# A two-layer image network on eight cores: tail of the mixer stage, with its norms, transforms and stores arranged anew

## The chip, the cores and the metric

One Trainium2 chip; the kernel runs on all 8 cores, each with its own images and no exchange between them. The metric is the device time in microseconds of the slowest core. Engines: TensorE (PE), VectorE (DVE), ScalarE (ACT), GpSimd (POOL), SyncE (SP).

## The reference

Two layers, each a spatial part and a part on tokens, in fp32. The input is x of shape (2, 32, 128, 128).

```python
def _inorm(x, g, b):                       # over one image
    return (x - mean) * rsqrt(var + 1e-5) * g + b
# layer 0, spatial: attention over 32 Fourier heads, then the mixer
attention = _inorm(projd + xa, norm_g[1], norm_b[1])
an = _inorm(attention, norm_g[2], norm_b[2])
m = _fno_layer(an, wM0, wM0s, bM0s, (H, W), (norm_g[3], norm_b[3]), act=True)
m = _fno_layer(m, wM1, wM1s, bM1s, (H, W), (norm_g[4], norm_b[4]), act=False)
output = _inorm(m, norm_g[5], norm_b[5]) + attention
# x = x + output; tokens: a spectral filter over 4096 (or 16384) positions
t = t + stu(_ln_t(t))                      # FFT convolution with 16 filters, then matrices
# layer 1: x = x + resample_conv(_ln_c(x)); t = t + experts(_ln_t(t))
```

`_fno_layer` is a spectral convolution (the low 32x32 modes times a weight) plus a skip `ws*x + bs`, with an image norm between them and, in the first of the two, a gelu behind.

## The kernel before

Each core holds 32 images of 128 x 128 (`NI`), which are the whole time axis of one batch entry, and owns 8 of them (`OWN`) in the end. Code is written engine by engine: each engine has its own instruction stream in program order, and semaphores join them. A stage ends with a barrier of all engines. The order of work around the change is set by hand, by slot numbers.

The stages, by their place in the profile: spectrum, attention, mix and project up to 225 us; **mixer** (`stage_mixer`, L1410) from 225 to 397 us; **filter** (`stage_stu_filter`, L2186) from 397 to about 600; then resampling and experts.

The mixer runs two spectral convolutions (`CONVS` = 16 steps: 8 steps of 4 images each, twice) as a pipeline of slots `t`. TensorE does rows (slot t), spectrum (t-1), inverse columns (t-2) and inverse rows (t-3) of one step; ScalarE copies between them and applies the gelu; VectorE multiplies by the weights (`multiply`), takes statistics (`stats`, bn_stats), and combines results. `at(t, offset)` gives the part j of 8 images whose turn it is: 2j + offset = t.

A norm of a part (`PartNorm`) is a chain over four engines: `squares` on VectorE; `moments`, two matmuls with ones on TensorE; `fold`, PSUM to SBUF on VectorE; `variance` on GpSimd, six operations on 128 x 8 numbers, each linked by a semaphore to the next where they depend; `find_root` on ScalarE; `invert` on VectorE; `finish` on GpSimd (a Newton step, the gain, and a bias). n4 and n5 are the norms of the first and the second convolution, n6 the norm of the mixer's output, `ln` (`RowNorm`) the norm of the tokens. `first` is the pair of norms before the mixer. In the trace all of them are called `s_n_...`; n4's tiles are named s6_n3, n5's s6_n4, n6's s6_n5 and ln's s6_n0 in the instruction order.

Behind n5 comes `join` (m += scale * f, with its statistics: n6's input), then n6, then `residual` (adds to the image and takes the row norm's statistics), then `ln`, then `tokens` (the normed images, written to `un`). Their slots are 2j + 15 for join, 16 and 17 for n6, 18 for residual, 19 and 20 for ln, 21 for tokens.

The tail, per part j: SyncE stores the tokens to `u_d` (L1470) and loads them back as `blocks` (L1477, two DMAs). ScalarE and VectorE split a block of 64 x 2048 into a high and a low half (`block_highs` L1704, L1625). TensorE transforms it in four groups of three matmuls of 512 columns into four PSUM banks. ScalarE copies the four banks to `xt` (L1712) and issues four stores of 256 KB to `xt_d` from its own queue (`store_spectra`, L1717). When a part is stored, SyncE loads its first eight rows as `x_first` (L1486). There are two buffers each of `ub` and `xt`. The filter stage then loads filter tiles from `g_d` (L2230), splits two of them (`take` L2301 on ScalarE, `low` L2337 on VectorE), splits `x_first` in four pieces (L2307, L2344) and starts its products.

## Time and profile before

| | us |
|---|---|
| median of 3 runs | 750.01 (748.78 to 753.91) |
| the profiled execution | 750.62 |
| its span on the slowest core (core 3) | 748.8 |
| spans of the 8 cores | 734.4 to 748.8 |
| busy on core 3: PE, DVE, ACT, POOL | 546.4, 494.3, 367.6, 206.9 |
| HBM | 56.17 MB read, 14.40 MB written |

The profile is one execution; the span of a core goes from its first to its last instruction, and the time of the execution is a little more. All times in the text count from the start of core 3's span. Busy time is an average over stages; the windows, which give it for stretches of time, tell more. In a timeline row, the bracket says how long the engine had been idle and what ended that.

### The profile page before, as it was taken

What the parts mean: (1) busy time and instruction counts of PE and PEld (TensorE: products, weight loads), DVE (VectorE), ACT (ScalarE), POOL (GpSimd) and SP (SyncE); (2) the same over time, 40 slices, a digit from 0 to 9 for tenths busy, and PEclk for the clock granted to TensorE, in tenths of its full rate; (3) what the DMA queues carried; (4) which work ended last, traced back from release to release, by engine and by line L of the source; (5) the groups of instructions that cost most, each with busy time, mean ns of one, the idle gap of its engine ahead of it and who ended that gap; (6) DMA issues with size and microseconds to landing.
All of it is one profiled execution on the core that took longest, in us unless ns stands there. A gap on an engine that the chain in (4) does not pass through costs nothing. (4 is left out here: it accounts for less than half of the span.)

```text
span 748.8 us, 9392 instructions; the slowest of 8 cores (734.4 to 748.8 us)
## 1 busy us (share of the span) xinstructions
PE 546.4 (73%) x2943; PEld 409.4 (55%) x2943; DVE 494.3 (66%) x1272; ACT 367.6 (49%) x804; POOL 206.9 (28%) x395
## 2 busy tenths in 40 slices
PE   0774637992846877730653999999999974999885
PEld 0542312220515756520433899999999963777663
DVE  5979797994644677687514887878878815322168
ACT  0344124331836768615544787877878722221043
POOL 0485477872465144466200000000000000000006
PEclk9997586997858889955556999999999975999967
DMA  6795484277830000003774535344253161000000
GB/s 174 207 272 181 97 185 101 57 171 131 234 85 2 1 1 1 1 1 96 187 189 125 170 96 161 99 129 131 90 143 115 46 127 43 1 0 1 0 1 28
DMA packets 78324, 72.64 MB, mean 97 GB/s; under 512 B 12049, under 2 KB 73425, under 8 KB 76354
## 3 DMA queue, kind: packets, MB, share of 16 engines
q1 hardware_dynamic: 72498, 65.15, 32.7%
q10 hardware_dynamic: 5200, 4.79, 2.8%
q0 software_dynamic: 576, 2.10, 1.0%
q8 instruction: 24, 0.39, 0.2%
q14 instruction: 26, 0.21, 0.1%
HBM read 56.17 MB, written 14.40 MB: 94 GB/s over the span
## 5 line engine op out<-in xcount | busy, mean ns | idle before, releaser
L2353 DVE TENSOR_TENSOR s_w_low<-s_psw,s_w_high 128x288 fp32r<-128x288 f32 (+1 forms) x256 | 106.3, 447 | 18.6 <-ACT s_w_high L2317 18.1
L2317 ACT ACTIVATE s_w_high<-s_psw 128x288 fp32r<-128x288 f32 (+1 forms) x256 | 100.9, 406 | 27.4 <-PE s_psw L155 26.2
L153 PE MATMUL s_psw<-s_t_high,s_x_high 128*128 128x288 f32 (+1 forms) x256 | 75.8, 296 | 18.7 <-DVE s_x_low L2344 18.5
L2337 DVE TENSOR_TENSOR s_t_low<-s_t_low,s_t_high 128x306 fp32r<-128x306 f32 (+1 forms) x128 | 59.1, 462 | 35.4 <-ACT s_t_high L2301 35.3
L154 PE MATMUL s_psw<-s_t_high,s_x_low 128*128 128x288 f32 (+1 forms) x256 | 75.3, 294 | 0.0
L155 PE MATMUL s_psw<-s_t_low,s_x_high 128*128 128x288 f32 (+1 forms) x256 | 75.1, 293 | 0.0
L2466 POOL MEMSET stu_me_low<- 128x24 f32 x4 | 0.3, 122 | 264.7 <-POOLq L2194 264.7
L2301 ACT ACTIVATE s_t_high<-s_t_low 128x306 fp32r<-128x306 f32 (+1 forms) x128 | 57.3, 448 | 25.1 <-DMA s_t_low<-g_d 15.2
L153 PEld LDWEIGHTS s_psw<-s_t_high,s_x_high 128*128 128x128 f32 x256 | 48.8, 191 | 25.6 <-DVE s_t_low L2337 20.3
L154 PEld LDWEIGHTS s_psw<-s_t_high,s_x_low 128*128 128x128 f32 x256 | 48.8, 190 | 5.3
L155 PEld LDWEIGHTS s_psw<-s_t_low,s_x_high 128*128 128x128 f32 x256 | 48.8, 191 | 0.0
L1500 DVE BATCH_NORM_STATS2 st<-s_f 128x6 f32<-128x128 f32 x96 | 20.4, 276 | 19.5 <-ACT s_f L1666 19.5
L1771 PEld LDWEIGHTS s_psa<-s_rows,s_xg 128*128 128x128 f32 x128 | 18.8, 222 | 22.1 <-ACT s_xg L1690 13.5
L1771 PE MATMUL s_psa<-s_rows,s_xg 128*128 128x128 f32 x128 | 20.6, 315 | 14.0 <-ACT s_xg L1690 9.5
L2749 POOL TENSOR_TENSOR s_part_b<-s_kept,s_g 128x512 f32<-128x512 f32 x2 | 3.0, 1512 | 100.5 <-DVE s_g L2677 100.5
L153 PE MATMUL s_acc<-s_w_high,stu_me_high 128*128 128x512 f32 x72 | 28.4, 395 | 0.8 <-DVE s_w_low L2353 0.8
L154 PE MATMUL s_acc<-s_w_high,stu_me_low 128*128 128x512 f32 x72 | 28.4, 395 | 0.0
L155 PE MATMUL s_acc<-s_w_low,stu_me_high 128*128 128x512 f32 x72 | 28.4, 395 | 0.0
L153 PE MATMUL s_acc<-s_w_high,stu_mo_high 128*128 128x512 f32 x68 | 26.8, 394 | 0.0
L154 PE MATMUL s_acc<-s_w_high,stu_mo_low 128*128 128x512 f32 x68 | 26.8, 394 | 0.0
L155 PE MATMUL s_acc<-s_w_low,stu_mo_high 128*128 128x512 f32 x68 | 26.8, 393 | 0.0
L1037 PE MATMUL s_psz<-s_y,prob_t 128*32 128x512 f32 x160 | 25.2, 637 | 1.4 <-DVE s_y L988 1.1
(454 smaller groups left out, 1515.4 us busy)
## 6 DMA issues: line engine op xcount, KB each, us to landing
s_t_low<-g_d SPq DMA_DIRECT2D x96, 153.0 KB
s_t_low<-g_d SPq DMA_DIRECT2D x32, 136.0 KB
xt_d<-xa ACTq DMA_DIRECT2D x16, 256.0 KB, 4.1
s_mload<-in_M_phi_plus SPq DMA_DIRECT2D x6, 512.0 KB, 8.5
s_mload<-in_M_phi_minus SPq DMA_DIRECT2D x6, 512.0 KB, 8.1
s_x_low<-xt_d SPq DMA_DIRECT2D x3, 1024.0 KB, 8.7
g_d<-big SPq DMA_DIRECT2D x2, 1120.0 KB, 7.1
...
```

Source lines behind the costliest of these rows:

```text
L153: matmul(out, lhs[0], rhs[0], start=start, stop=False)
L154: matmul(out, lhs[1], rhs[0], start=False, stop=False)
L155: return matmul(out, lhs[0], rhs[1], start=False, stop=stop)
L1037: mm = pe.matmul(psz[at:at + T, nh, :], w[:, oc, :], product(n, j)[:, 512 * h:512 * h + 512], start=(oc == 0 and j < 2), stop=(oc == OCS - ...
L1500: ins = v.bn_stats(st[:, one, :], x[:, one, :])
L1771: mm = pe.matmul(ps_a[:, t % 2, j, :], xg[:, t % 2, j, :], rows[:, :], start=True, stop=True)
L2301: act.activation(tf[0][:, m % RING, 0:width], raw[:, m % RING, 0:width], ACT.Copy).then_inc(t_high, 1)
L2317: act.activation(spread(w[0], n, q, s), bank(n, q, s), ACT.Copy).then_inc(w_high, 1)
L2337: v.tensor_tensor(tf[1][:, m % RING, 0:width], raw[:, m % RING, 0:width], tf[0][:, m % RING, 0:width].bitcast(F32), ALU.subtract).then_inc ...
L2353: v.tensor_tensor(spread(w[1], n, q, s), bank(n, q, s), spread(w[0], n, q, s).bitcast(F32), ALU.subtract)\
L2466: p.memset(t[..., edge].bitcast(F32), 0.0).then_inc(padded, 1)
L2749: p.tensor_tensor(part_b[:, j, :, :], kept[:, j, 1, :, :], g1[:, j, 4:8].unsqueeze(2).broadcast_to([128, 4, HW]), ALU.mult)\
```

## The change

It has five parts. (1) Image norms: VectorE's fold now computes the second moment and the square of the mean (four operations, one wait on itself, for one); GpSimd's variance keeps two of its six operations; the gain is multiplied into the constants of the Newton step (`norm_step`, made once at the start), so a finish has one operation less; n6 computes a bias for part 0 alone, the only one that is read. The row norm's variance takes four operations and a mean for eight in all, one of them unlinked. (2) The slots: join from 2j + 15 to 2j + 14, and from the head of its slot to its end; n6, residual and ln one slot sooner; tokens, transform and copies too. (3) The split, the transform and the copies go in four pieces of 512 columns with a semaphore count each. (4) The spectra are stored by SyncE, in eight DMAs a part (rows 0 to 7 first, then 8 to 31), with two semaphores; part 0's stand ahead of the last tokens' store. The stage waits for all stores at its end, and x_first is loaded as soon as the first eight rows are there. The own images are copied (`own`) in slot 20 instead of 30. (5) The filter stage splits x_first ahead of its first two tiles.

```diff
@@ ValueTables / stage_spectrum, once at the start
+        self.norm_step = self.sb("norm_step", [128, 2, 6])
+            p.wait_ge(norm_loaded, 32)
+            p.tensor_scalar(k.norm_step[:, 0, :], k.norm_g[:, :], -0.5, None, ALU.mult)
+            p.tensor_scalar(k.norm_step[:, 1, :], k.norm_g[:, :], 1.5, None, ALU.mult)
@@ PartNorm.fold (VectorE) and PartNorm.variance (GpSimd)
-        v.tensor_copy(self.m3[:, self.part(j), :], self.sums(j).rearrange("p (i c) -> p i c", c=3)).then_inc(self.folded, 1)
+        g, sums = self.part(j), self.sums(j).rearrange("p (i c) -> p i c", c=3)
+        sq, mean2, m2 = (sums[:, :, c] for c in range(3))
+        v.tensor_copy(self.e[:, g], sq)
+        v.tensor_scalar(self.mean[:, g], mean2, 0.5, None, ALU.mult).then_inc(self.kept, 1)
+        v.wait_ge(self.kept, j + 1)
+        v.scalar_tensor_tensor(out=self.e[:, g], in0=m2, scalar=1.0 / HW, in1=self.e[:, g], op0=ALU.mult, op1=ALU.add)
+        v.scalar_tensor_tensor(out=self.y[:, g], in0=self.mean[:, g], scalar=1.0, in1=self.mean[:, g],
+                               op0=ALU.mult, op1=ALU.mult).then_inc(self.folded, 1)
...
-        p.tensor_scalar(self.e[:, g], m2, 1.0 / HW, None, ALU.mult)
-        link(p.tensor_scalar(self.mean[:, g], mean2, 0.5, None, ALU.mult))
-        p.tensor_tensor(self.y[:, g], self.mean[:, g], self.mean[:, g], ALU.mult)
-        link(p.tensor_tensor(self.e[:, g], self.e[:, g], sq, ALU.add))
         link(p.tensor_tensor(self.e[:, g], self.e[:, g], self.y[:, g], ALU.subtract))
         p.tensor_scalar(self.veps[:, g], self.e[:, g], 0.0, 1e-5, ALU.max, ALU.add).then_inc(self.var_ready, 1)
@@ newton, finish
-        link(p.tensor_scalar(self.y[:, g], self.y[:, g], -0.5, 1.5, ALU.mult, ALU.add))
+        link(p.tensor_scalar(self.y[:, g], self.y[:, g], step[0], step[1], ALU.mult, ALU.add))
...
-        ins = p.tensor_scalar(self.scale[:, g], self.scale[:, g], self.gain, None, ALU.mult)
@@ RowNorm.variance (finish takes over the two halves: -0.125 and 1.5 in newton, -0.5 for the bias)
+        p.tensor_tensor(self.y[:, g], *half(2), ALU.add)
         link(p.tensor_tensor(self.e[:, g], *half(1), ALU.subtract))
-        link(p.tensor_tensor(self.y[:, g], *half(2), ALU.add))
+        p.tensor_scalar(self.y[:, g], self.y[:, g], 4.0 / HW, 4e-5, ALU.mult, ALU.add)
         link(p.tensor_tensor(self.e[:, g], self.e[:, g], self.e[:, g], ALU.mult))
-        link(p.tensor_scalar(self.e[:, g], self.e[:, g], 0.25, None, ALU.mult))
-        link(p.tensor_scalar(self.y[:, g], self.y[:, g], 1.0 / HW, 1e-5, ALU.mult, ALU.add))
...
-        link(p.tensor_scalar(self.mean[:, g], self.mean[:, g], 0.5, None, ALU.mult))
@@ stage_mixer, SyncE
+            def store_spectra(j, first, last, stored):
+                u, n = j % 2, last - first
+                sp.wait_ge(x_copied, 4 * j + 4)
+                for h in range(2):
+                    for c in range(2):
+                        row = 2 * NQ * h + NQ * c + first
+                        sp.dma_start(sub(a["xt_d"], (((2 * j + c) * HB + HB // 2 * h) * NQ + first) * ROW, [[ROW, n], [NQ * ROW, HB // 2], [1, ROW]]),
+                                     xt[u][row:row + n, :].rearrange("q (p f) -> q p f", f=ROW)).then_inc(stored[u], 16)
+            def load_first(j):
+                sp.wait_ge(xf_stored[j % 2], 64 * (j // 2 + 1))
...
             for j in range(PARTS):
+                if j == PARTS - 1:
+                    store_spectra(0, 0, QG, xf_stored)
+                    store_spectra(0, QG, NQ, x_stored)
                 store_tokens(j)
                 load_blocks(j)
-            for j in range(PARTS):
-                sp.wait_ge(x_stored[j % 2], 64 * (j // 2 + 1))
...
+            for j in range(1, PARTS):
+                store_spectra(j, 0, QG, xf_stored)
+                store_spectra(j, QG, NQ, x_stored)
+                load_first(j - 1)
+            load_first(PARTS - 1)
+            for u in range(2):
+                sp.wait_ge(x_stored[u], 128)
@@ stage_mixer, VectorE: offsets (and join from 15, ahead of the statistics, to 14, behind attend)
-                for norm, offset in ((n4, 5), (n5, 13), (n6, 16)):
+                for norm, offset in ((n4, 5), (n5, 13), (n6, 15)):
...
+                    for n in range(4):
+                        v.wait_ge(ub_high, 4 * j + n + 1)
+                        v.tensor_tensor(low[:, chunk(n)], blocks[j][:, chunk(n)], high[:, chunk(n)].bitcast(F32), ALU.subtract)\
+                         .then_inc(ub_ready, 1)
@@ GpSimd: n6 computes its bias for part 0 alone
-                for norm, offset, shifted in ((n4, 6, True), (n5, 14, False), (n6, 17, True)):
+                for norm, offset, shifted in ((n4, 6, PARTS), (n5, 14, 0), (n6, 16, 1)):
@@ ScalarE
+                for n in range(4):
+                    if j >= 2:
+                        s_.wait_ge(dft_done, 4 * (j - 2) + n + 1)
+                    s_.activation(ub[j % 2][0][:, chunk(n)], blocks[j][:, chunk(n)], ACT.Copy).then_inc(ub_high, 1)
...
-                        s_.dma_start(sub(a["xt_d"], ((2 * j + c) * HB + HB // 2 * h) * NQ * ROW, [[ROW, NQ], [NQ * ROW, HB // 2], [1, ROW]]),
...
-                if t == CONVS + 14:
+                if t == CONVS + 4:
@@ TensorE
+                        pe.wait_ge(ub_ready, 4 * j + n + 1)
@@ stage_stu_filter, ScalarE (VectorE's low(0, 0) and low(0, 1) move in the same way)
-            take(0, 0)
-            take(0, 1)
             act.wait_ge(stu.x_first_loaded, 16 * SEGS)
             for part_ in FIRST_PARTS:
                 act.activation(xs[0][:, 0, part_, :, :], stu.x_first[:, part_, :, :], ACT.Copy).then_inc(first_high, 1)
+            take(0, 0)
+            take(0, 1)
```

SyncE's queue at the mixer's end, from the store of the third part's tokens. Before:

```order
L1470 DMA u_d<-s6_bs 128x8x128
L1477 DMA s6_m<-u_d 32x2048 x2
L1470 DMA u_d<-s6_z 128x8x128
L1477 DMA s6_m<-u_d 32x2048 x2
L1486 DMA stu_x_first<-xt_d 32x2048 x4
```

After:

```order
L1493 DMA xt_d<-xa 8x8x256 x4
L1493 DMA xt_d<-xa 24x8x256 x4
L1476 DMA u_d<-s6_z 128x8x128
L1483 DMA s6_m<-u_d 32x2048 x2
L1493 DMA xt_d<-xa 8x8x256 x4
L1493 DMA xt_d<-xa 24x8x256 x4
L1498 DMA stu_x_first<-xt_d 32x2048
L1493 DMA xt_d<-xa 8x8x256 x4
L1493 DMA xt_d<-xa 24x8x256 x4
L1498 DMA stu_x_first<-xt_d 32x2048
L1493 DMA xt_d<-xa 8x8x256 x4
L1493 DMA xt_d<-xa 24x8x256 x4
```

The eight rows of x4 are 32 stores; ScalarE's queue had 16. The first eight stand ahead of the last tokens (`u_d<-s6_z`) and of their load (`s6_m<-u_d`).

VectorE from the fold of n5's part 3 (s6_n4) and n6's part 2 (s6_n5) to n6's part 3. Before:

```order
L1114 COPY s6_n4_m3<-s6_psm 128x24
L1135 RECIPROCAL s6_n5_inv<-s6_n5_root 128x8
L1540 SCALAR_TENSOR_TENSOR s6_f<-s6_f,s6_n4_scale,s6_m 128x128 x8
L1500 BN_STATS st<-s6_f 128x6 x8
L1094 SCALAR_TENSOR_TENSOR st<-st 128x16
L1114 COPY s6_n5_m3<-s6_psd 128x24
L1135 RECIPROCAL s6_n4_inv<-s6_n4_root 128x8
L1135 RECIPROCAL s6_n0_inv<-s6_n0_root 128x8
L1552 SCALAR_TENSOR_TENSOR acts<-s6_f,s6_n5_scale,acts 128x128 x8
L1500 BN_STATS st<-acts 128x6 x8
L1135 RECIPROCAL s6_n5_inv<-s6_n5_root 128x8
L1540 SCALAR_TENSOR_TENSOR s6_f<-s6_f,s6_n4_scale,s6_m 128x128 x8
```

After:

```order
L1124 SCALAR_TENSOR_TENSOR s6_n4_y<-s6_n4_mean 128x8
L1120 COPY s6_n5_e<-s6_psd 128x8
L1121 TENSOR_SCALAR s6_n5_mean<-s6_psd 128x8
L1123 SCALAR_TENSOR_TENSOR s6_n5_e<-s6_psd,s6_n5_e 128x8
L1124 SCALAR_TENSOR_TENSOR s6_n5_y<-s6_n5_mean 128x8
L1143 RECIPROCAL s6_n0_inv<-s6_n0_root 128x8
L1578 SCALAR_TENSOR_TENSOR acts<-s6_f,s6_n5_scale,acts 128x128 x8
L1526 BN_STATS st<-acts 128x6 x8
L1143 RECIPROCAL s6_n4_inv<-s6_n4_root 128x8
L1143 RECIPROCAL s6_n5_inv<-s6_n5_root 128x8
L1566 SCALAR_TENSOR_TENSOR s6_f<-s6_f,s6_n4_scale,s6_m 128x128 x8
L1526 BN_STATS st<-s6_f 128x6 x8
```

Before, join of part 2 (s6_f<-s6_f,s6_n4_scale) stands between the two folds; after, both folds stand together (the first row is the end of n5's, which has four like the next) and the join of part 3 comes at the end of the next slot, behind residual (acts<-s6_f) and its statistics.

GpSimd in slot 20 of the new order and in slot 21 of the old one, around the row variance (s6_n0, from st) of part 1. Before:

```order
L1140 TENSOR_TENSOR s6_n0_y<-s6_n0_inv 128x8
L1141 TENSOR_TENSOR s6_n0_y<-s6_n0_y,s6_n0_veps 128x8
L1142 TENSOR_SCALAR s6_n0_y<-s6_n0_y 128x8
L1143 TENSOR_TENSOR s6_n0_scale<-s6_n0_y,s6_n0_inv 128x8
L1178 TENSOR_TENSOR s6_n0_y<-s6_n0_mean,s6_n0_scale 128x8
L1179 TENSOR_SCALAR s6_n0_bias<-s6_n0_y 128x8
L1165 TENSOR_TENSOR s6_n0_e<-st 128x8
L1166 TENSOR_TENSOR s6_n0_y<-st 128x8
L1167 TENSOR_TENSOR s6_n0_e<-s6_n0_e 128x8
L1168 TENSOR_SCALAR s6_n0_e<-s6_n0_e 128x8
L1169 TENSOR_SCALAR s6_n0_y<-s6_n0_y 128x8
L1170 TENSOR_TENSOR s6_n0_veps<-s6_n0_e,s6_n0_y 128x8
```

After:

```order
L1173 TENSOR_TENSOR s6_n0_y<-st 128x8
L1174 TENSOR_TENSOR s6_n0_e<-st 128x8
L1175 TENSOR_SCALAR s6_n0_y<-s6_n0_y 128x8
L1176 TENSOR_TENSOR s6_n0_e<-s6_n0_e 128x8
L1177 TENSOR_TENSOR s6_n0_veps<-s6_n0_e,s6_n0_y 128x8
L1178 TENSOR_TENSOR s6_n0_mean<-st 128x8
L1148 TENSOR_TENSOR s6_n4_y<-s6_n4_inv 128x8
L1149 TENSOR_TENSOR s6_n4_y<-s6_n4_y,s6_n4_veps 128x8
L1150 TENSOR_SCALAR s6_n4_y<-s6_n4_y,norm_step 128x8
L1151 TENSOR_TENSOR s6_n4_scale<-s6_n4_y,s6_n4_inv 128x8
L1148 TENSOR_TENSOR s6_n5_y<-s6_n5_inv 128x8
L1149 TENSOR_TENSOR s6_n5_y<-s6_n5_y,s6_n5_veps 128x8
```

Before, the variance of the row norm follows a row finish, and n5's scale (s6_n4_scale) of part 3 was made ahead of both; after, it is made behind the row variance (s6_n4_y, s6_n4_scale), and n6's scale behind it.

## Rows read from the trace of the kernel before

**Rows 1.** Windows: us, busy PE, PEld, DVE, ACT, POOL, then PEclk, DMA share, GB/s

```profile
320.00:340.00 20.00, 5.36 (x15) 3.21 (x14) 17.21 (x83) 2.24 (x7) 12.43 (x57) 0.50 0.00 1
340.00:360.00 20.00, 2.18 (x7) 1.89 (x8) 13.18 (x51) 11.76 (x28) 13.35 (x54) 0.50 0.48 130
380.00:400.00 20.00, 5.46 (x12) 3.77 (x12) 0.81 (x1) 4.79 (x13) 0.00 (x0) 0.50 0.60 147
```

**Rows 2.** Timelines around n4's variance of part 1, GpSimd, VectorE, ScalarE

```profile
266.89 1.05 POOL L1121 TENSOR_SCALAR s_n_e<-s_n_m 128x8 f32<-128x8 f32 x1 [8.45 <-DVE s_n_m L1114]
...
268.39 1.35 POOL L1124 TENSOR_TENSOR s_n_e<-s_n_e,s_n_m 128x8 f32<-128x8 f32 x1
...
270.11 0.26 POOL L1126 TENSOR_SCALAR s_n_veps<-s_n_e 128x8 f32<-128x8 f32 x1
...
266.73 1.12 DVE L1532 SCALAR_TENSOR_TENSOR s_f<-s_f,s_n_scale,s_m 128x128 f32<-128x128 f32 x4
...
270.40 0.21 ACT L1131 ACTIVATE s_n_root<-s_n_veps 128x8 f32<-128x8 f32 x1 [3.34 <-POOL s_n_veps L1126]
```

**Rows 3.** Timelines, GpSimd's gain operation and VectorE's wait for the second half's norm

```profile
222.00 0.33 POOL L1216 TENSOR_SCALAR s_n_as<-s_n_as,norm_g 128x16 f32<-128x16 f32 x1
...
239.44 4.22 DVE L1508 TENSOR_SCALAR s_xg<-xa,s_n_cs,s_n_cb 128x128 f32<-128x128 f32 x2 [3.42 <-POOL s_n_cb L1221]
```

**Rows 4.** Timelines in the last slots, VectorE's waits and GpSimd's row variance

```profile
344.05 0.18 DVE L1114 COPY s_n_m<-s_psd 128x24 f32<-128x24 f32 x1 [1.14 <-PE s_psd L1109]
...
352.76 2.21 DVE L1552 SCALAR_TENSOR_TENSOR acts<-s_f,s_n_scale,acts 128x128 f32<-128x128 f32 x8 [1.48 <-POOL s_n_bias L1154]
...
348.38 0.21 POOL L1165 TENSOR_TENSOR s_n_e<-st 128x8 f32<-128x8 f32 x1 [0.65 <-DVE st L1500]
...
350.60 0.20 POOL L1140 TENSOR_TENSOR s_n_y<-s_n_inv 128x8 f32<-128x8 f32 x1
```

**Rows 5.** Timelines of the tail, ScalarE and SyncE; last, the block loads' landing

```profile
364.36 0.60 ACT L1712 ACTIVATE xa<-s_psa 128x512 f32<-128x512 f32 x1 [0.51 <-PE s_psa L155]
364.99 4.05 ACTq L1717 DMA_DIRECT2D xt_d<-xa  x4
369.14 1.91 ACT L1704 ACTIVATE s_ub_high<-s_m 64x2048 fp32r<-64x2048 f32 x1 [4.18 <-PE s_psd L155]
...
388.48 3.59 ACTq L1717 DMA_DIRECT2D xt_d<-xa  x4
...
364.71 0.38 SPq L1470 DMA_DIRECT2D u_d<-s_z  x1
369.10 1.61 SPq L1477 DMA_DIRECT2D s_m<-u_d  x2
...
395.27 0.30 SPq L1486 DMA_DIRECT2D stu_x_first<-xt_d  x1
397.14 1.36 SPq L2230 DMA_DIRECT2D s_t_low<-g_d  x2
...
DMA to landing us min/median/max: 3.1/4.0/5.2
```

**Rows 6.** Windows: a token store, part 3's stores, filter loads alone

```profile
343.40:346.60 3.20, 0.61 (x3) 0.49 (x3) 2.34 (x10) 0.34 (x3) 2.53 (x12) 0.50 0.54 164
388.40:395.20 6.80, 0.00 (x0) 0.00 (x0) 0.00 (x0) 0.05 (x1) 0.00 (x0) 0.50 0.72 184
397.20:402.40 5.20, 0.00 (x0) 0.00 (x0) 0.00 (x0) 0.04 (x1) 0.00 (x0) 0.50 0.32 72
```

**Rows 7.** A window with one part's transform; timelines at the filter stage's start

```profile
367.20:372.80 5.60, 5.45 (x12) 3.77 (x12) 1.72 (x1) 3.41 (x5) 0.00 (x0) 0.50 0.99 263
...
402.36 0.46 ACT L2301 ACTIVATE s_t_high<-s_t_low 128x306 fp32r<-128x306 f32 x1 [13.91 <-DMA s_t_low<-g_d]
...
403.55 2.17 ACT L2307 ACTIVATE s_x_high<-stu_x_first 128x512 fp32r<-128x512 f32 x4
...
405.04 0.58 PE L153 MATMUL s_psw<-s_t_high,s_x_high 128*128 128x288 f32 x1 [18.52 <-DVE s_x_low L2344]
```

More of the change, by code:

```diff
@@ L1078, in __init__ @@
         self.st, self.ones, self.ps = k.st, k.ones, ps
-        self.gain, self.shift = k.norm_g[:, n:n + 1], k.norm_b[:, n:n + 1]
-        self.m3 = sb("m3", [128, NI, 3])
+        self.step, self.shift = [k.norm_step[:, i, n:n + 1] for i in range(2)], k.norm_b[:, n:n + 1]
         self.steps = range(2, NS + 2, 2)
@@ L1563, in tokens @@
                     o = slice(OWN * j + i, OWN * j + i + 1)
[L1564 to L1565 removed]
+                    ins = v.tensor_scalar(un[j][:, i, :], k.x[:, OWN * j + i, :], ln.scale[:, o], ln.bias[:, o],
+                                          ALU.mult, ALU.add)
                 ins.then_inc(u_normed, 1)
@@ L1612, in _ @@
                     attend(t - 6)
+                for j in at(t, 14):
+                    join(2 * j)
+                    join(2 * j + 1)
+                    join_stats(2 * j)
+                    join_stats(2 * j + 1)
+                    n6.squares(v, j)
                 if t == 4:
@@ L1740, in _ @@
                     first.find_root2(s_, 1)
-                for norm, offset in ((ln, 19), (n4, 5), (n5, 13), (n6, 16)):
+                for norm, offset in ((ln, 18), (n4, 5), (n5, 13), (n6, 15)):
                     for j in at(t, offset):
@@ L1779, in conv @@
                     pe.matmul(out, cols[:, 128:256], yt[:, s % 2, :, 64:128], start=False, stop=True).then_inc(spec_done, 1)
-                for norm, offset in ((n4, 5), (n5, 13), (n6, 16)):
+                for norm, offset in ((n4, 5), (n5, 13), (n6, 15)):
                     for j in at(t, offset):
```

84 lines of the change are left out of this document (34 added, 50 removed).

## The prediction

> **What bounds the kernel now.** I read the windows of 20 us first. A core works through one stage at a time, so each stage must be read by itself. From 320 to 340 us VectorE is busy 17.2 of 20 us and GpSimd 12.4; from 340 to 360 us no engine exceeds 13.4 of 20; from 380 to 400 us every engine is nearly idle while DMA stands at 0.60 [rows 1]. So the mixer's end is a chain of waits and transfers, and what is saved or added on it moves all that follows. The timelines of each engine give the chain: row norm, tokens stored, blocks loaded, split, segment transform, spectra stored, first spectra loaded, next stage. The last 1 MB of spectra leaves ScalarE's queue at 388.48, is landed when SyncE goes on at 395.27, and the first filter load is issued at 397.14 [rows 5]. From there TensorE waits until 405.04 [rows 7]. Earlier, the places where an engine waits for GpSimd's small operations are the other lever: ScalarE waited 3.34 us, to 270.40, for a variance [rows 2], VectorE 3.42 us at 239.44 [rows 3].
>
> **The change part by part**, as a shift against the profiled execution (750.6 us, its span 748.8 us; the runs' median of 750.0 lies 0.6 below it).
>
> *Fewer GpSimd operations, folds in four.* A variance falls from six operations to two. Six of a row norm's kind, with links, start 0.28 us apart (eight from 348.38 to 350.60 [rows 4]), so about 1.1 us less; its fold on VectorE grows by three operations, 0.4 us. A finish loses the gain's operation (0.33 us [rows 3]); with the gap behind it 0.4, less some 0.1 for the pointer operand that another one takes. On the path: the project stage ends with such a finish (-0.3); the wait at 239.44 comes behind two more (-0.6). At 266.89 the variance took 3.5 us instead of 1.6, because two of its operations took 1.05 and 1.35 us instead of 0.2; the first ran beside VectorE's scalar_tensor_tensor of 266.73 [rows 2]. With two operations left, the first waits for that one at most: about -1.5. Elsewhere a table load or a fold's slack covers it. Sum -2.5; bounds -0.9 (the contention stays) and -3.5 (it goes).
>
> *Join, second norm, row norm a slot sooner.* A join now stands at the end of its slot and its sums stand ahead of the inverse transform in TensorE's queue, so the convolution's last results come later: replaying slots 14 to 18 with the rows' durations, the join of part 2 ends 2 us later than now. n5's fold no longer waits for TensorE (n6's still does, 1.14 us [rows 4]), but in slot 20 the join of part 3 needs a scale that GpSimd computes behind the row variance of part 1, and that cannot start before VectorE's statistics end. The row variance held GpSimd 348.38 to 350.60, 2.2 us [rows 4]; the new one about 1.3, and the finish 1.2: VectorE stands still 2.5 us there. Later, 1.5 us of waiting at 352.76 [rows 4] and the bias operations go. In sum the row norm's last statistics are 3 us late, the last copy of the first spectra (call it K; 364.96 now [rows 5]) +2.2. Bounds 0 and +4.
>
> *Pieces, and stores on SyncE.* ScalarE loses the issues, 4.05 us for part 0 [rows 5]. But SyncE's queue takes eight stores ahead of the last tokens, which are ready at K (now stored at 364.71, blocks at 369.10 [rows 5]). What counts is W, the time in which the DMA engines move one part's 1 MB. Now 184 GB/s over 6.8 us is 1.25 MB, the part's 1.05 MB and some of an earlier load, at a share of 0.72: 4.9 us of all 16 engines, 4.1 if the load is taken off; I call it 4.4 [rows 6]. The new stores have 8 and 24 rows instead of 32. The filter loads, eight rows of g_d each, never filled the engines: 0.32 on average over 5.2 us, with eight of them queued [rows 6]. If only 8 and 12 engines carry the stores, the busiest get 96 KB instead of 64. At 69 ns per KB (now) W is 6.6, at the token store's pace (0.54 x 3.2 us for 32 KB an engine [rows 6], 54 ns per KB) 5.2. I take 5.8, between.
> Then, from K: issue to first data 1.2, W, tokens 1.7, landing 1: K + W + 3.9; load of the blocks 4.3 (4.0 to 5.2 [rows 5]): K + W + 8.2. ScalarE splits part 3 ahead of copying part 2: 2.1 for the four pieces (1.91 for the whole [rows 5]), one copy 0.6, four groups of three matmuls 5.2 (12 in 5.5 [rows 7]), last copy 0.6: the last copy ends at K + W + 16.7 = K + 22.5 (now 23.5). The stores of parts 2 and 3 follow one another in one queue: part 2 starts at K + W + 13.9, part 3 W + 0.6 later, ends W after, lands 0.9 after: K + 3W + 15.4 = K + 32.8; now 395.27 - 364.96 = 30.3. So +2.5. Bounds: W = 4.4, -1.7; W = 6.6, +5.5 (+4.9 by the formula, and 0.6 as part 2's stores then also queue behind part 1's).
>
> *Stage end.* No load stands between the last landing and the barrier: -0.3. *Filter stage.* The first spectra are split (2.17 us [rows 7]) ahead of the first filter tiles and not behind; they land while those tiles are still on their way, so the split lies in ScalarE's wait, 13.9 us now. TensorE can start once one tile is split, 0.46 and about as much on VectorE after 402.36: 403.4 instead of 405.04, -1.6; ScalarE, and VectorE behind it, have 2.2 less to do there. I take -1.9; bounds -1.6 and -2.2. The piece copies and `own`, moved to an idle place of ScalarE, cost nothing on the path; without that cover `own` costs 2.4.
>
> Sum: -2.5 + 2.2 + 2.5 - 0.3 - 1.9 = 0.0: 750.6 on the profile's scale, 750.0 as a median.
>
> On W the Trainium skill, "DMA: Bandwidth & Descriptors", section on why a DMA increments its semaphore by 16, has a rule: a DMA is spread over the largest number of engines up to 16 that divides both slowest dimensions, so 8 rows go to 8 and 24 to 12. The share of the filter loads agrees. By that rule with today's time per KB, W would be 6.6. The same page, "Issuing engines are not separate DMA queues", says that moving the issue to another engine saves only the sequencer's time; no row here moves a store between queues.
>
> **The rivals.**
> *The stores are as quick as now and win the chain (faster).* For it: an engine moved 32 KB in 1.7 us in the token store but 64 KB in 4.4 in the spectra's, so it may have room [rows 6]. Against it: the share of the filter loads. W = 4.4: -2.5 + 2.2 - 1.7 - 0.3 - 1.9 = -4.2, 745.8; if the reordering costs nothing as well, 743.6.
> *The stores run on fewer engines at today's pace (slower).* At SyncE's queue; W = 6.6 gives -2.5 + 2.2 + 5.5 - 0.3 - 1.9 = +3.0, 753.0; with the reordering at +4, 754.8. It decides from W = 5.8 on, where the sum is zero, at about 3.5 us per us of W. For it: 0.32 [rows 6]. Against it: HBM and the queue are shared by fewer at a time.
> *The GpSimd operations save nothing:* contention takes the two left as it took the six, and slots are bound by other engines. -0.9 for -2.5: 751.6.
>
> **How the numbers follow.** Forecast (within 2 us of 750.0) 0.42, stores quick 0.25, stores on fewer engines 0.24, nothing saved 0.09. Under 1% no difference can be told from none in this kernel, so the edges are 742.5 and 757.5. Of the quick case a third reaches below 742.5 only with the upstream bound -3.5 and a free reordering: 0.08 in all. Of the slow case nearly half goes beyond 757.5, with W near 7.5 (64 KB in 4.9 us, times 1.5) and the reordering at its upper bound: 0.11. The rest, 0.81, is within. Range: from 744.5, which takes in most of the quick case, to 756, most of the slow one.
>
> **What would show it.** Right: the variance after the fold at slot 7 ends within 1.6 us of the fold; the join of part 3 waits about 2.5 us for GpSimd; DMA share stays near 0.6 to 0.7 while a part's stores run alone; from the last copy to SyncE's end 10 us instead of 6.8; TensorE starts the filter stage 6.3 us after the first filter load is issued instead of 7.9. Wrong: a share near 1.0 and a part landing in 6.8 us (W = 4.4); blocks of part 3 landed less than 12 us after K; no wait at the join of part 3. The prediction is wrong as a whole if the last landing comes outside 391 to 401 us.

## The result: 759.5 us, slower by 1.1%

The changed kernel takes 759.51 us (median of 18 runs, 756.9 the fastest) against 751.73 (18 runs, 748.78) for the kernel before on the same chip: ratio 1.0108, 95% interval 1.0091 to 1.0124, some 8 us more. Forecast were 750.0 us and no difference; the time lies above the range of 744.5 to 756. Some executions of every kernel are slower, with a lower granted clock on one die: medians here are of all runs, ratios leave these out.

The profiled execution of the changed kernel spans 759.0 us on core 7, where the page of before had 748.8 on core 3. The page's part 1 (busy time of each engine) and two lines of its part 6 (DMA issues, KB each):

```profile
PE 544.9 (72%) x2943; PEld 406.9 (54%) x2943; DVE 496.5 (65%) x1326; ACT 366.5 (48%) x816; POOL 188.5 (25%) x311
...
xt_d<-xa SPq DMA_DIRECT2D x16, 192.0 KB
s_x_low<-xt_d SPq DMA_DIRECT2D x3, 1024.0 KB, 10.2
```

GpSimd has lost 84 instructions and 18 us of busy time, and nobody is busier than before by more than 3 us. The loss is waiting, and SyncE's queue shows where. Timeline of SyncE, to be held against [rows 5]:

```profile
367.71 6.62 SPq L1493 DMA_DIRECT2D xt_d<-xa  x8
374.37 1.41 SPq L1476 DMA_DIRECT2D u_d<-s_z  x1
380.26 0.78 SPq L1483 DMA_DIRECT2D s_m<-u_d  x2
381.10 7.21 SPq L1493 DMA_DIRECT2D xt_d<-xa  x8
...
389.63 7.07 SPq L1493 DMA_DIRECT2D xt_d<-xa  x8
...
397.34 7.92 SPq L1493 DMA_DIRECT2D xt_d<-xa  x8
405.31 1.39 SPq L1498 DMA_DIRECT2D stu_x_first<-xt_d  x2
409.95 5.56 SPq L2254 DMA_DIRECT2D s_t_low<-g_d  x7
```

A part's eight stores hold the queue for 6.6 to 7.9 us, where ScalarE's four took 4.05 and 3.59 [rows 5]. The tokens of part 3, ready at 367.7, leave at 374.37, and from 381 to 407 us the queue hardly rests. ScalarE's timeline shows what that does:

```profile
366.62 1.06 ACT L1742 ACTIVATE xa<-s_psa 128x512 f32<-128x512 f32 x2
...
385.51 2.18 ACT L1733 ACTIVATE s_ub_high<-s_m 64x512 fp32r<-64x512 f32 x4 [10.69 <-DMA s_m<-u_d]
...
391.62 1.08 ACT L1742 ACTIVATE xa<-s_psd 128x512 f32<-128x512 f32 x2 [2.01 <-DMA xt_d<-xa]
...
393.80 0.60 ACT L1742 ACTIVATE xa<-s_psa 128x512 f32<-128x512 f32 x1 [0.61 <-PE s_psa L155]
...
410.81 2.19 ACT L2329 ACTIVATE s_x_high<-stu_x_first 128x512 fp32r<-128x512 f32 x4 [16.41 <-DMA stu_x_first<-xt_d]
```

K, the end of the first part's copies, is 367.68 here. ScalarE waits 10.69 us for the last blocks, then 2.01 us for part 1's stores to free the second `xt`, and copies last at 394.40. Part 3's stores then stand behind part 2's until 397.34. Windows (columns as in [rows 6]):

```profile
381.10:388.30 7.20, 0.00 (x0) 0.02 (x1) 2.05 (x3) 2.79 (x6) 0.00 (x0) 0.50 0.69 166
397.30:405.30 8.00, 0.00 (x0) 0.00 (x0) 0.00 (x0) 0.00 (x0) 0.00 (x0) 0.50 0.64 156
```

Where only stores run, the DMA engines stand at 0.64 and move 156 GB/s. They are neither full nor idle.

Cores start a stage at different times, so for the kernels below I took from each core's timelines four moments: S, SyncE's load of `segment_dft` at the head of the mixer; K; the last copy L; and F, the first filter load. The table has the medians over the eight cores, and of a part's issue (from the first to the last of its stores leaving the queue) over all that a trace shows apart. The issue ends before the data has landed.

| kernel | S to K | K to L | K to F | S to F | issue of a part |
|---|---|---|---|---|---|
| before | 139.97 | 23.51 | 32.19 | 172.04 | 3.43 |
| changed | 140.78 | 26.11 | 41.91 | 182.82 | 7.15 |
| norm_ops | 135.48 | 22.66 | 31.05 | 166.46 | |
| norm_filter | 135.11 | 22.63 | 31.23 | 166.33 | |
| old_slots | 134.71 | 24.25 | 32.81 | 167.76 | |
| act_queue | 139.27 | 22.29 | 30.74 | 169.99 | 3.50 |
| moments_behind | 134.75 | 22.33 | 30.86 | 165.95 | |
| stores_alone | 138.77 | 27.99 | 42.51 | 181.51 | 7.36 |
| tokens_first | 139.77 | 23.91 | 40.37 | 180.30 | 7.48 |
| whole_rows | 139.78 | 22.25 | 31.00 | 171.12 | 3.00 |
| halves | 139.56 | 25.24 | 39.69 | 179.08 | 6.45 |
| half_columns | 139.53 | 21.90 | 30.97 | 171.05 | 4.23 |
| halves_ordered | 140.73 | 23.24 | 33.43 | 174.36 | 5.09 |
| 8_24_ordered | 141.30 | 24.34 | 36.39 | 177.65 | 5.47 |
| whole_tokens_first | 135.17 | 17.86 | 27.28 | 162.29 | 3.79 |
| own_early | 135.10 | 17.95 | 27.58 | 162.28 | 3.73 |
| halves_of_sbuf | 134.84 | 17.72 | 25.86 | 160.73 | 3.09 |
| all_mended | 135.45 | 17.77 | 26.13 | 161.67 | 3.01 |

Before to changed, S to F grows by 10.8 us: 0.8 until K and 9.7 behind it. What follows F is 1.3 us shorter (344.3 and 343.0).

### The profile page after: what moved, and what is told of

Its sections match the earlier page's. It is cut to its first block and busy times, and to the rows that moved or that the text cites. A ratio compares the mean times of both kernels' runs of the same rounds, so it can differ in the third digit from the quotient of the medians.

```text
span 759.0 us, 9401 instructions; the slowest of 8 cores (742.4 to 759.0 us)
## 1 busy us (share of the span) xinstructions
PE 544.9 (72%) x2943; PEld 406.9 (54%) x2943; DVE 496.5 (65%) x1326; ACT 366.5 (48%) x816; POOL 188.5 (25%) x311
## 5 line engine op out<-in xcount | busy, mean ns | idle before, releaser
L2341 ACT ACTIVATE s_w_high<-s_psw 128x288 fp32r<-128x288 f32 (+1 forms) x256 | 100.3, 405 | 27.6 <-PE s_psw L155 26.4
```

Of the source, the lines that this page charges most:

```text
L2341: act.activation(spread(w[0], n, q, s), bank(n, q, s), ACT.Copy).then_inc(w_high, 1)
```

## Experiments

Each run has its ratio to the kernel before, run beside it on the same chip.

**Which part costs what.** norm_ops is the kernel before with part (1) of the change alone:

```diff
-                for norm, offset, shifted in ((n4, 6, True), (n5, 14, False), (n6, 17, True)):
+                for norm, offset, shifted in ((n4, 6, PARTS), (n5, 14, 0), (n6, 17, 1)):
...
-        link(self.newton(p, link, j, self.scale[:, g]))
-        ins = p.tensor_scalar(self.scale[:, g], self.scale[:, g], self.gain, None, ALU.mult)
+        ins = self.newton(p, link, j, self.scale[:, g], self.step)
```

> The kernel before with the norms of the change alone: gain folded into the Newton step, sums folded by four VectorE operations, fewer GpSimd operations, VectorE's tokens as scale and bias; slots, transforms, stores and filter stage as before. The prediction's term is -2.5 us (bounds -0.9 to -3.5), about 748.6 us. The traces so far have part 0's last copy 5.3 us sooner after the start of the stage in old_slots, which also has the transforms in pieces: if the norms are all of it, 746 us; if GpSimd's operations are covered by other work, 751 us.

745.28 us, ratio 0.9934 (0.9902 to 0.9966): about -5 us. S to K falls by 4.5 us, nearly twice the term of -2.5 and more than its bound of -3.5. Timeline of GpSimd, core 3, at the place of [rows 2]:

```profile
268.06 0.24 POOL L1131 TENSOR_TENSOR s_n_e<-s_n_e,s_n_y 128x8 f32<-128x8 f32 x1 [8.45 <-DVE s_n_y L1124]
268.39 0.25 POOL L1132 TENSOR_SCALAR s_n_veps<-s_n_e 128x8 f32<-128x8 f32 x1
```

The two operations that are left take 0.24 and 0.25 us, where two of the six had taken 1.05 and 1.35. ScalarE's copies of the convolution's results show where the gain gathers: counted from S, the median over the cores of the third is 27.7 us instead of 28.6, of the sixth 45.3 instead of 49.2, of the thirteenth 80.0 instead of 86.1; of the sixteenth and last some 3.5 us are left. I had priced two places and put the rest at nothing.

norm_filter adds the order of the filter stage:

```diff
-            take(0, 0)
-            take(0, 1)
             act.wait_ge(stu.x_first_loaded, 16 * SEGS)
             for part_ in FIRST_PARTS:
                 act.activation(xs[0][:, 0, part_, :, :], stu.x_first[:, part_, :, :], ACT.Copy).then_inc(first_high, 1)
+            take(0, 0)
+            take(0, 1)
```

> The kernel before with the norms of the change and the order of the filter stage (x_first split ahead of the first tiles). It differs from norm_ops by the filter order alone (prediction: -1.9 us, bounds -1.6 to -2.2), and from old_slots (743.9 us) by the transforms in pieces alone, which the prediction counted inside its +2.2 us for the move. If each is as predicted: about 746.7 us, with the pieces worth -2.8. If x_first lands too late for the new order, the same as norm_ops.

744.59 us, 0.9934 (0.9907 to 0.9962): no gain that could be measured. TensorE does start 1.2 us sooner after F (5.0 for 6.2, medians over the cores), but the next tiles are not there, and what follows F is only 0.3 us shorter (343.9 and 343.6). ScalarE's timeline in norm_filter, core 3, and under it a row of norm_ops, where the third tile needs no wait:

```profile
390.30 2.19 ACT L2310 ACTIVATE s_x_high<-stu_x_first 128x512 fp32r<-128x512 f32 x4 [9.92 <-DMA stu_x_first<-xt_d]
...
395.28 0.46 ACT L2306 ACTIVATE s_t_high<-s_t_low 128x306 fp32r<-128x306 f32 x1 [1.50 <-DMA s_t_low<-g_d]
...
397.66 0.46 ACT L2306 ACTIVATE s_t_high<-s_t_low 128x306 fp32r<-128x306 f32 x1 [1.32 <-DMA s_t_low<-g_d]
```

```profile
400.90 0.44 ACT L2306 ACTIVATE s_t_high<-s_t_low 128x306 fp32r<-128x306 f32 x1
```

old_slots adds the transforms in pieces (part 3 of the change), so it has everything but the slots and the stores:

```diff
-                s_.activation(ub[j % 2][0][:, :], blocks[j], ACT.Copy).then_inc(ub_high, 1)
+                for n in range(4):
+                    if j >= 2:
+                        s_.wait_ge(dft_done, 4 * (j - 2) + n + 1)
+                    s_.activation(ub[j % 2][0][:, chunk(n)], blocks[j][:, chunk(n)], ACT.Copy).then_inc(ub_high, 1)
```

> The kernel before with everything of the change but the slots and the stores: fewer GpSimd operations, folds in four, transforms in pieces, x_first split ahead of the tiles; join, second norm and row norm in their old slots, stores on ScalarE's queue. It differs from the run before it (act_queue) by the slots alone. The prediction puts the slots at +2.2 us: then 2.2 us under that run, about 747.5 us and 4 us under the kernel before. The rival, that the slots gain (the first tokens are stored some 2 us sooner after the start of the stage in the changed kernel): 1 to 2 us above that run.

743.88 us, 0.9899 (0.9867 to 0.9931). The intervals of norm_filter and this one overlap, and the traces have S to F 1.4 us longer here, so what the pieces give stays open within some 2 us. act_queue is the changed kernel with ScalarE's four stores again, and differs from old_slots by the slots alone:

```diff
-                for norm, offset in ((n4, 5), (n5, 13), (n6, 16)):
+                for norm, offset in ((n4, 5), (n5, 13), (n6, 15)):
```

> The changed kernel with the stores back on ScalarE's queue as four DMAs of 32 rows behind each part's copies, x_first loaded once they have landed; slots, pieces, norms and the order in the filter stage stay as changed. If the stores on SyncE are the whole loss, the stretch from part 0's last copy to the filter stage's first load is again about 32 us (42.3 in the changed kernel): about 749.5 us. The rival, that the slots (join and norms one slot sooner) or the transforms in pieces cost more than 2 us of it: above 752 us.

748.25 us, 0.9952 (0.9934 to 0.9970), 4 us above old_slots; K comes 4.6 us later. It also splits the changed kernel: from act_queue to it the ratio rises from 0.9952 to 1.0108, 11.7 us, by the stores alone. stores_alone does that one part to the kernel before:

```diff
+                if j == PARTS - 1:
+                    store_spectra(0, 0, QG, xf_stored)
+                    store_spectra(0, QG, NQ, x_stored)
                 store_tokens(j)
                 load_blocks(j)
```

> The kernel before with the stores alone as in the change: on SyncE, 8 and 24 rows, part 0's ahead of the tokens of part 3, x_first behind each part's stores. Norms, slots, transforms in one piece and filter stage as before. If the loss is additive, the stretch from part 0's last copy to the filter stage's first load grows from 32.2 to about 42 us and the time is about 761 us (+10). The rival, that the loss needs the earlier slots: under 755 us.

759.07 us, 1.0131 (1.0098 to 1.0164): +9.8 us with K to F at 42.5. The loss needs no other part of the change.

**Why the slots cost.** TensorE's timeline in act_queue (core 5), and under it that of old_slots (core 3):

```profile
323.09 0.62 PE L1112 MATMUL s_psd<-st,ones 128*128 128x24 f32 x2 [3.25 <-DVE st L1098]
323.54 0.60 PE L1113 MATMUL s_psd<-st,ones 128*128 128x24 f32 x2
323.97 2.05 PE L1800 MATMUL s_psb<-s_icols,s_z 128*128 128x128 f32 x8
```

```profile
317.62 1.70 PE L1797 MATMUL s_psb<-s_icols,s_z 128*128 128x128 f32 x7
319.11 1.92 PE L1803 MATMUL s_pso<-s_bs,s_irows 128*128 128x512 f32 x2
321.98 0.62 PE L1112 MATMUL s_psd<-st,ones 128*128 128x24 f32 x2 [0.96 <-DVE st L1098]
```

With the join at the end of slot 14 and the moments (L1112) in slot 15, TensorE waits 3.25 us for the join's sums with the inverse transform (L1800) queued behind; with the old slots the inverse transform is through by then. moments_behind puts the moments at the end of their slot:

```diff
-                for norm, offset in ((n4, 5), (n5, 13), (n6, 15)):
+                for norm, offset in ((n4, 5), (n5, 13)):
...
                 conv(t)
+                for j in at(t, 15):
+                    n6.moments(pe, j)
```

> The run act_queue (748.3 us, new slots, stores on ScalarE) with TensorE's two small matmuls of the second norm's moments behind the inverse transforms of their slot instead of ahead of them. In act_queue TensorE waits 3.25 us there for VectorE's statistics with the last images' inverse transform (L1800) queued behind, ScalarE waits 8.02 us for that, and part 3's join comes 4.7 us later than in old_slots (743.9 us). Theory A (this wait is what the slots cost): most of the 4 us comes back, 744.5 to 746 us, and part 0's last copy comes 136 us after the stage's first load instead of 139.3. The rival, that VectorE's or GpSimd's order costs it: 748 us.

746.95 us, 0.9919 (0.9884 to 0.9954). K is at 134.75 us, all of the 4.5 us back. In the time it is 2.5 us by the ratios (0.9952 and 0.9919), whose intervals still overlap. The wait that the prediction had named is still there; VectorE's timeline, core 5:

```profile
339.09 2.19 DVE L1549 SCALAR_TENSOR_TENSOR s_f<-s_f,s_n_scale,s_m 128x128 f32<-128x128 f32 x8 [2.61 <-POOL s_n_scale L1151]
```

In the changed kernel it is 2.60 us. So the wait for GpSimd was forecast to 0.1 us and was not what the move costs.

**Why the stores cost.** tokens_first puts part 0's stores behind the tokens and blocks of part 3:

```diff
             for j in range(PARTS):
-                if j == PARTS - 1:
-                    store_spectra(0, 0, QG, xf_stored)
-                    store_spectra(0, QG, NQ, x_stored)
                 store_tokens(j)
                 load_blocks(j)
+            store_spectra(0, 0, QG, xf_stored)
+            store_spectra(0, QG, NQ, x_stored)
```

> The changed kernel with part 0's eight stores behind the store and the block loads of part 3 in SyncE's queue, instead of ahead of them. Theory A (slow split transfers): the blocks of part 3 land some 8 to 10 us sooner, but SyncE still has 4 x 7.2 us of stores from about 4 us after the last copy of part 0, so the filter stage's first load moves from 42.3 to about 38 us after that copy: about 755 us. Theory B (order): the last copy returns to about 23 us after part 0's last copy and the whole loss goes: about 750 us.

758.54 us, 1.0104 (1.0061 to 1.0147). The last copy comes 2.2 us sooner, K to F shrinks by 1.5. The order of tokens and stores is a small part of it; SyncE's queue on core 5 holds sixteen stores in a row, at 0.9 us each:

```profile
368.99 0.77 SPq L1483 DMA_DIRECT2D s_m<-u_d  x2
369.80 14.37 SPq L1493 DMA_DIRECT2D xt_d<-xa  x16
```

whole_rows leaves the order and stores a part in four DMAs of 32 rows:

```diff
-                store_spectra(j, 0, QG, xf_stored)
-                store_spectra(j, QG, NQ, x_stored)
+                store_spectra(j, 0, NQ, x_stored)
```

> The changed kernel with each part's spectra stored on SyncE as four DMAs of 32 rows (256 KB) in place of eight of 8 and 24 rows; the order of SyncE's queue and all else stay. Theory A (the split transfers are the slow thing: the trace of the changed kernel has 6.62 to 7.92 us for a part's eight, that of before 3.12 to 4.05 us for four): a part's issue falls to about 4 us, the tokens of part 3 leave 2.8 us sooner, the last part no longer waits behind the part before it, and the first load of the filter stage comes about 32 us after the last copy of part 0's spectra instead of 42.3: about 750 us. Theory B (the queue order is the slow thing: tokens of part 3 stand behind part 0's stores, all stores in one queue): the issue of a part stays near 7 us or the order alone keeps the 42 us, and the time stays at 757 to 760 us.

748.37 us, 0.9959 (0.9938 to 0.9980), equal to act_queue: a part is issued in 3.0 us on SyncE, in 3.5 on ScalarE. SyncE's timeline for part 0, core 3:

```profile
364.55 2.96 SPq L1493 DMA_DIRECT2D xt_d<-xa  x4
```

So it is how the rows are cut. By the Trainium skill, "DMA: Bandwidth & Descriptors", section "Issuing engines are not separate DMA queues", DMAs run on the same 16 DMA engines whoever issues them, and another issuer saves only the time of issuing; these two runs agree (748.37 and 748.25). halves cuts at row 16, half_columns cuts the columns instead:

```diff
-                    store_spectra(0, 0, QG, xf_stored)
-                    store_spectra(0, QG, NQ, x_stored)
+                    store_spectra(0, 0, NQ // 2, xf_stored)
+                    store_spectra(0, NQ // 2, NQ, x_stored)
```

> The changed kernel with the spectra still stored in eight DMAs a part on SyncE, but split 16 and 16 rows instead of 8 and 24. In the changed kernel the four of 8 rows take 2.96 us to issue and the four of 24 rows 4.25 us; the four of 32 rows in whole_rows take 2.96 us. Theory A (the rows per DMA decide, as a DMA of 8 or 24 rows is spread over 8 or 12 of the 16 DMA engines): a part's eight take 3 to 4 us and the time is that of whole_rows, about 748 us. Theory B (the number of DMAs decides, each costing 0.75 to 0.9 us to issue): a part's eight take 6 to 7 us and the time stays at 756 to 760 us.

```diff
+                        for g in range(2):
+                            sp.dma_start(sub(a["xt_d"], ((2 * j + c) * HB + HB // 2 * h + HB // 4 * g) * NQ * ROW,
+                                             [[ROW, n], [NQ * ROW, HB // 4], [1, ROW]]),
+                                         xt[u][row:row + n, HB // 4 * ROW * g:HB // 4 * ROW * (g + 1)].rearrange("q (p f) -> q p f", f=ROW))\
+                              .then_inc(stored[u], 16)
```

> The changed kernel with eight DMAs a part on SyncE, each of all 32 rows but half of their columns (128 KB): as many and as large as in halves (16 rows, all columns: 6.3 to 7.2 us for a part's eight, 757.3 us), with as many rows as in whole_rows (four of 256 KB: 3.0 us, 748.4 us). Theory A (the number of DMAs in SyncE's queue costs, 0.8 to 0.9 us each): a part's eight take 6 to 7 us, 756 to 758 us. Theory B (the rows of a DMA cost: fewer than 32 rows carry fewer bytes a us): 3 to 4.5 us a part and 748 to 751 us.

halves: 757.26 us, 1.0086 (1.0056 to 1.0116), 6.45 us a part. half_columns: 746.72 us, 0.9971 (0.9946 to 0.9997), 4.23 us a part. Both have eight DMAs of 128 KB, so neither number nor size is the cause. SyncE's timeline for part 0, halves (core 5) and then half_columns (core 7):

```profile
366.19 6.31 SPq L1493 DMA_DIRECT2D xt_d<-xa  x8
```

```profile
364.98 3.80 SPq L1494 DMA_DIRECT2D xt_d<-xa  x8
```

The windows of halves (core 5), and then of whole_rows (core 3), while part 3 is stored:

```profile
394.20:401.40 7.20, 0.00 (x0) 0.00 (x0) 0.00 (x0) 0.00 (x0) 0.00 (x0) 0.50 0.86 167
```

```profile
386.90:392.00 5.10, 0.00 (x0) 0.00 (x0) 0.00 (x0) 0.05 (x1) 0.00 (x0) 0.50 0.96 242
```

In halves the engines are busy 0.86 of the time and move only 167 GB/s, so each takes longer for a KB (share over rate is 1.3 times that of whole_rows). Here few engines, the prediction's reason for the slow case, can't be it. In the changed kernel it is otherwise: its window of part 3 has a share over rate like that of whole_rows (0.64 for 156 GB/s, 0.96 for 242), and what it lacks there is busy engines. The next two runs keep the DMAs and change their order. halves_ordered:

```diff
-                for h in range(2):
-                    for c in range(2):
-                        row = 2 * NQ * h + NQ * c + first
+                for turn in range(2):
+                    for high in range(2):
+                        for h in range(2):
+                            first = NQ // 2 * high
+                            store_rows(j, h, turn, first, first + NQ // 2, x_stored if high else xf_stored)
```

> The run halves (eight DMAs of 16 rows a part, 757.3 us) with the same eight DMAs in another order: for each of the two values of c the four row ranges 0 to 15, 64 to 79, 16 to 31 and 80 to 95 (plus 32 for the second), so that no two of four DMAs in a row read SBUF rows that differ only by 32. In halves they came as rows 0, 32, 64, 96 and then 16, 48, 80, 112. Theory A (DMAs in flight that read the same part of SBUF get in each other's way; 32 rows apart is the same part, 16 and 64 rows apart is not): a part's eight take about 4 us instead of 6.3 to 7.2 and the time is 747 to 749 us. Theory B (a DMA of fewer than 32 rows carries fewer bytes a us by itself): nothing changes, 756 to 758 us. By the Trainium skill, SBUF - State Buffer, section on the DMA port swizzle, a partition and the one 32 further share one of 16 ports, and rows 0 to 15 reach four of them, which is theory A.

8_24_ordered, the changed kernel with its own 32 stores in another order:

```diff
+                for turn in range(2):
+                    for first, last, stored in ((0, QG, xf_stored), (QG, NQ, x_stored)):
+                        for h in range(2):
+                            store_rows(j, h, turn, first, last, stored)
```

> The changed kernel itself (8 and 24 rows, 759.5 us) with the same eight DMAs a part in the order low rows h 0, low rows h 1, high rows h 0, high rows h 1 for c 0, then the same for c 1; in the changed kernel the four low ones come first. Theory A as in the run before: a part's eight take 4 to 5 us instead of 6.6 to 7.9, time 748 to 751 us. Theory B: 757 to 760 us. A third reading, that 8 and 24 rows are spread over 8 and 12 of the 16 engines: between them, about 5.8 us a part and 753 us.

752.72 us, 1.0008 (0.9969 to 1.0047), and 755.75 us, 1.0040 (1.0007 to 1.0073): by the ratios 5.9 us under halves and 5.1 under the changed kernel. A part's issue falls from 6.45 to 5.09 us and from 7.15 to 5.47 us, K to F from 39.7 to 33.4 and from 41.9 to 36.4, by order alone. whole_rows has 31.0, so the order is 6.3 of 8.7 us in halves and 5.5 of 10.9, half, in the changed kernel. Windows while part 3 is stored, halves_ordered (core 7) and then 8_24_ordered (core 4):

```profile
393.50:398.80 5.30, 0.00 (x0) 0.00 (x0) 0.00 (x0) 0.00 (x0) 0.00 (x0) 0.50 0.86 226
```

```profile
396.20:401.70 5.50, 0.00 (x0) 0.00 (x0) 0.00 (x0) 0.00 (x0) 0.00 (x0) 0.50 0.70 204
```

Two causes show side by side. The order changes the time an engine takes for a KB: at a share of 0.86 the rate rises from 167 to 226 GB/s, and from 0.64 for 156 to 0.70 for 204 the share over rate falls by a sixth. The cut at 8 and 24 rows keeps the share low, in either order. Over the issue of part 3 the medians of all cores say the same: share 0.83 at 166 GB/s and 0.88 at 226 for 16 rows, 0.63 at 153 and 0.67 at 197 for 8 and 24.

By the Trainium skill, "SBUF — State Buffer", section on the DMA port swizzle, partitions 0 to 31 reach 8 of 16 ports, 0 to 15 four, and 32 further is the same port again. In the slow orders every second pair of neighbours in the queue lies 32 rows apart, so they would share ports; the gain from the order agrees. That the shared rows of SBUF are the reason is argued from this and not shown, since the order also changes which addresses of HBM the neighbours write. By the other rule, from the Trainium skill, "DMA: Bandwidth & Descriptors", section on why a DMA increments its semaphore by 16, a DMA of 16 rows goes to 16 engines, one of 8 rows to 8 and one of 24 to 12; shares of 0.86 in halves and 0.64 in the changed kernel agree.

With the order mended a part still takes 5.1 to 5.5 us to issue and not 3.0. Part of this is the measure: at 242 GB/s the 1.05 MB of a part last some 4.3 us (an estimate), longer than whole_rows takes to issue them, and half_columns, with eight DMAs too, takes 4.23. Of the rest, the low share explains some for 8 and 24 rows; for 16 rows it stays open.

**A better kernel.** whole_tokens_first is old_slots with stores of 32 rows on SyncE, part 0's behind the last tokens and blocks:

```diff
             for j in range(PARTS):
                 store_tokens(j)
                 load_blocks(j)
+            store_spectra(0, 0, NQ, x_stored)
+            for j in range(1, PARTS):
+                store_spectra(j, 0, NQ, x_stored)
+                load_first(j - 1)
```

> Old slots, norms, pieces and filter order of the change, stores on SyncE as four DMAs of 32 rows a part, part 0's behind the store and the loads of part 3. It differs from old_slots (743.9 us) by the queue of the stores alone. There each part's copies come 8.8 us after the last part's, since ScalarE issues four stores for 3 to 4.5 us between them; on SyncE they take 3 us beside the copies. If ScalarE's issue is what spaces the parts: the last copy comes about 18 us after part 0's instead of 24.3, and the time is 739 to 741 us. The rival, that the last stores, or x_first behind them in one queue, take it back: 743 to 745 us.

743.23 us, 0.9893 (0.9843 to 0.9944). In the trace K to F is 5.5 us shorter than in old_slots, but the time is not told apart from its 743.88 here. own_early moves `own` off ScalarE's last stretch:

```diff
-                if t == CONVS + 14:
+                if t == CONVS + 5:
```

> The run whole_tokens_first (743.2 us) with the eight copies of own, 2.45 us on ScalarE between the copies of parts 2 and 3, moved to nine slots earlier, where ScalarE waits. If they are on the chain of the last part: 2 us less, 741 us, and the first load of the filter stage comes 25 us after part 0's last copy instead of 27.3. The rival, that part 3's copies wait for the landing of part 1's stores or the DMA engines are the bound there (0.93 to 0.96 busy from 366 to 384 us in that run): the same as it, 743 us.

738.69 us, 0.9848 (0.9819 to 0.9877); again beside all_mended:

> The run own_early once more, beside the run all_mended on one chip: slots of the kernel before, stores of 32 rows on SyncE in the order 0, 32, 64, 96. It had 738.7 us. If the new slots, once TensorE's wait is mended, gain something, it is 1 to 2 us above all_mended; if they are neutral, equal to it within 1 us.

740.10 us, 0.9871 (0.9841 to 0.9901). K to F is 27.6 and 27.4 instead of 27.3: `own` was not on the chain. halves_of_sbuf alternates between the two 64-row halves:

```diff
-                for h in range(2):
-                    for c in range(2):
+                for c in range(2):
+                    for h in range(2):
```

> The run own_early (738.7 us) with the four DMAs of a part in the order rows 0, 64, 32, 96 in place of 0, 32, 64, 96. By theory A of halves_ordered, neighbours then read different parts of SBUF and a part leaves in less than 3.0 to 3.6 us: 737 to 738 us. By theory B, or if the DMA engines are busy anyway (0.93 to 0.96): the same, 738.7 us.

741.16 us, 0.9861 (0.9804 to 0.9917): a part's issue falls from 3.73 to 3.09 us and K to F from 27.6 to 25.9, too little for the time to show. all_mended is the changed kernel with the moments behind, stores of 32 rows in that order, and part 0's behind the tokens; its diff is those of moments_behind, whole_tokens_first and halves_of_sbuf together.

> The changed kernel with the three faults that the runs showed mended: TensorE's moments of the second norm behind the inverse transforms of their slot; the spectra in four DMAs of 32 rows a part, alternating between rows 0, 64, 32 and 96; part 0's behind the store and loads of part 3. If the gains add up: part 0's last copy 134.8 us after the start of the stage, the filter stage's first load 26 us behind that (42 in the changed kernel), and the time 736 to 740 us, about 20 us under the changed kernel (759.5) and 12 under the one before. The rival, that what is saved here is lost behind it (the filter stage's loads, the clock): 743 to 746 us.

739.96 us, 0.9858 (0.9826 to 0.9889): 1.4% under the kernel before, and equal to own_early, so the new slots, mended, neither gain nor lose. SyncE's queue on core 0:

```profile
359.81 0.38 SPq L1476 DMA_DIRECT2D u_d<-s_z  x1
364.06 0.77 SPq L1483 DMA_DIRECT2D s_m<-u_d  x2
364.87 6.19 SPq L1493 DMA_DIRECT2D xt_d<-xa  x8
...
375.03 2.92 SPq L1493 DMA_DIRECT2D xt_d<-xa  x4
...
379.80 2.48 SPq L1493 DMA_DIRECT2D xt_d<-xa  x4
...
387.78 5.99 SPq L2252 DMA_DIRECT2D s_t_low<-g_d  x8
```

Two parts are stored one behind the other in 6.19 us, less than one part in the changed kernel.

## Why the prediction was wrong

*Fewer GpSimd operations, folds in four: -2.5.* Right in kind, mis-sized: -4.5 until K, beyond the bound of -3.5, and -5.0 us in the time, whose interval (-7.4 to -2.6) does not exclude it. The check on slot 7 held: the variance ends 0.6 us after the fold. What failed is "elsewhere a table load or a fold's slack covers it".

*Join, second norm, row norm a slot sooner: +2.2.* Measured +4.6 until K and +4.0 in the time, at or just beyond the bound of +4. The step that failed is the delay itself. The sentence that the sums stand ahead of the inverse transform in TensorE's queue was right, but replayed as 2 us; the 2.5 us for GpSimd (measured 2.60) was added as a cost, and moments_behind has it without the loss. These two terms err in opposite directions: -0.3 forecast until K, +0.8 found.

*Stores on SyncE: +2.5.* This is the term that decided: +9.8 to +11.7. Two things in it failed. The first is the size of W. It was taken as 5.8 with bounds of 4.4 and 6.6; a part held the queue for 7.15 us (6.6 to 7.9), and at the window's 156 GB/s its 1.05 MB last 6.7 us (an estimate). The reasoning on engines that carry 8 or 24 rows was not wrong, as the share of 0.64 lay within the 0.6 to 0.7 that were forecast. What it left out is that the same DMAs in another order give back 5.5 us of K to F. The second is the chain behind W. With W at 7.15 the prediction's own formula gives the last landing at K + 36.9 instead of K + 32.8, and the whole sum +4.1 us, still within the range. It came later: SyncE issued its last load by 406.7 and then waited for the stores. With the 1.6 us that lay between the last such load and F before (395.57 to 397.14 [rows 5]) the last landing is near 408.4, K + 40.7, outside the 391 to 401 us that were named as proof of error. The formula lacks the late landing of part 3's tokens, at K + 12.6 (380.26, when their load was issued) where it has 10.5 with that part's 6.62 us, the slower blocks (5.25 us for 4.3), and the wait for the second `xt` (2.01), which it does not have at all. From the last copy to the landing 14 us passed and not 10. The rival on fewer engines was the nearest case (753.0, at most 754.8); its mechanism was part of the cause, its time too low, and at 0.24 its chance too small.

*Stage end and filter stage: -0.3 and -1.9.* The start of TensorE came sooner (4.5 us after F for 6.8, medians over the cores), but the first spectra landed at 410.8, behind the first filter load (409.95), so "they land while those tiles are still on their way" held only just; and where they landed in time (norm_filter) the tiles behind them took the gain back. Measured: nothing beyond the uncertainty in the time; the stretch behind F is 0.3 us shorter by the order alone and 1.3 us in the changed kernel as a whole.

In sum, about: -5.0 (norms), +4.0 (slots), +9.8 to +11.7 (stores), 0 to -2.6 (pieces and filter order): +6 to +11, around the 8 us measured. That two terms missed in opposite directions kept the total error smaller than that of the stores.

## What to carry to other kernels

Before cutting a DMA so that a small piece lands sooner, ask which rows its neighbours in the queue move, and how many engines carry it: the same bytes in the same number of DMAs took 4.2, 5.1 or 6.5 us. A queue that takes over another engine's stores needs the whole time of these stores free ahead of what stands behind them. When a producer moves to the end of its slot, look what is queued behind its consumer: some 1 us of matmuls for a norm's sums, 3.25 us late, cost 4.5 us until K by what waited behind them.
